# Sums of edge blocks added two visits late, attention and denominators in one product, and the cell's blocks in new places

## The diff under test

It has three parts. In both stages that sum edges, VectorE adds the result of the visit before the last (`add_older`) ahead of writing the new mask; before, it added the result of the last visit (`add_last`) behind the mask. Attention's product of 128 columns and the denominators' product of 4 columns become one product of 132 columns, whose results lie in three PSUM banks and are read by three instructions in place of one. In the cell, the second and third block take other places among TensorE's products, and the third and fourth block other places in VectorE's program.

```diff
-        kvb = m.sb("kvb", [P, KT, P], F32)
-        ksb = m.sb("ksb", [P, KT, HPT], F32)
+        heads = m.sb("heads", [P, KT, HW], F32)
+        kvb, ksb = heads[:, :, 0:P], heads[:, :, P:HW]
...
-        den = pa[1][:, 0:TPG * KT * HPT].rearrange("p (j b h) -> p j b h", j=TPG, b=KT)
+        att_banks = [(bank[:, 0:n * HW].rearrange("p (o c) -> p o c", o=n), first, n)
+                     for bank, first, n in ((pcf[:, 0, :], 0, 3), (pcf[:, 1, :], 3, 3), (pa[1][:, :], 6, 2))]
...
-                pe.sem_inc(summed, 1)
+                pe.sem_inc(summed, 2)
...
-                        pe.wait_ge(added, v + 1)
+                        pe.wait_ge(added, v + 2)
...
-                    for j in range(TPG):
-                        for b in range(KT):
-                            ins = pe.matmul(pc[:, j, b * P:(b + 1) * P],
-                                            qphi[:, b, j * P:(j + 1) * P], kvb[:, b, :],
+                    for bank, first, n in att_banks:
+                        if first == 2 * 3 and not (isinstance(g, int) and g == 0):
+                            pe.wait_ge(h_done, FT * (g - 1) + 4)
+                        for o in range(n):
+                            j, b = divmod(first + o, KT)
+                            ins = pe.matmul(bank[:, o, :], qphi[:, b, j * P:(j + 1) * P], heads[:, b, :],
                                             start=True, stop=True, skip_group_check=True)
...
-                    for j in range(TPG):
-                        for b in range(KT):
-                            ins = pe.matmul(den[:, j, b, :], qphi[:, b, j * P:(j + 1) * P], ksb[:, b, :],
-                                            start=True, stop=True, skip_group_check=True)
...
-                        pe.wait_ge(rec_done, 2 * g + 3)
+                        pe.wait_ge(attn_done, g + 2)
...
-                def add_last(v):
-
-                    t = dve.snap(last, min_val=0, max_val=RT - 1)
+                def add_older(v, done):
+
+                    t = dve.snap(older, min_val=0, max_val=RT - 1)
                     dve.wait_ge(summed, v + 1)
                     dve.wait_ge(added, v + 1)
                     red = keep["red"][:, bass.ds(t, 1), :].rearrange("p a d -> p (a d)")
-                    was = seg[:, bass.ds((v + 1) % 2, 1), 0:RW].rearrange("p a d -> p (a d)")
-                    dve.tensor_tensor(red, was, red, ALU.add).then_inc(added, 1)
+                    was = seg[:, bass.ds(v % 2, 1), 0:RW].rearrange("p a d -> p (a d)")
+                    dve.tensor_tensor(red, was, red, ALU.add).then_inc(done, 1)
+
+                def add_rest(done):
+
+                    add_older(dve.snap(visit), added)
+                    dve.reg_mov(older, last)
+                    dve.reg_add(visit, visit, 1)
+                    add_older(dve.snap(visit), done)
...
                     with dve.Fori(0, visits):
                         v = dve.snap(visit)
+                        add_older(v, added)
                         t = dve.snap(tile, min_val=0, max_val=RT - 1)
                         dve.scalar_tensor_tensor(
                             hot[:, bass.ds(v % 2, 1), :, :].rearrange("p a c n -> p (a c) n"),
...
-                        add_last(v)
+                        dve.reg_mov(older, last)
                         dve.reg_mov(last, tile)
...
                 def attention(g):
...
-                    dve.tensor_tensor(attn.rearrange("p j (h c) -> p (j h) c", c=HD),
-                                      pc[:, :, :].rearrange("p j (h c) -> p (j h) c", c=HD),
...
+                    for bank, first, n in att_banks:
+                        ins = dve.tensor_tensor(by_head[:, first:first + n, :, :],
+                                                bank[:, :, 0:P].rearrange("p o (h c) -> p o h c", c=HD),
+                                                rec[:, first:first + n, :].unsqueeze(3)
+                                                .broadcast_to([P, n, HPT, HD]), ALU.mult)
...
# the cell: TensorE's program of a slot (the waits on added and summed and add_older as above)
+                    hidden_new(g, u, 1)
                     if present(g, 1):
                         segment(super_c(i, u, 1))
-                    hidden_new(g, u, 1, after=present(g, 1))
-                    reset_gate(g, u, 1)
+                    reset_gate(g, u, 1, after=present(g, 1))
                     input_new(g, u, 1)
+                    if present(g, 2):
+                        segment(super_c(i, u, 2))
                     if not final(g):
-                        counts(g + 1, g)
+                        counts(g + 1, g, after=present(g, 2))
                     update_gate(g, u, 1)
                     if not final(g):
                         messages(g + 1)
-                    if present(g, 2):
-                        segment(super_c(i, u, 2))
-                    if not final(g):
-                        relations(g + 1, after=present(g, 2))
+                        relations(g + 1)
                     if present(g, 3):
                         segment(super_c(i, u, 3))
...
# the cell: VectorE's program of a slot
+                    segment(g, u, i, 2)
                     candidate(g, 1)
-                    segment(g, u, i, 2)
+                    segment(g, u, i, 3)
                     blend(g, u, 1)
-                    segment(g, u, i, 3)
                     if not final(g):
                         low_r(g + 1)
```

More of the change, by code:

```diff
@@ L54 @@
 HPT = P // HD
+HW = P + HPT
 NE = 8
@@ L422, in mix_phase @@
         bq, g1, n1b, b1 = (col[:, 0:KT], col[:, KT:2 * KT], col[:, 2 * KT:3 * KT], col[:, 3 * KT:])
-        kvb = m.sb("kvb", [P, KT, P], F32)
-        ksb = m.sb("ksb", [P, KT, HPT], F32)
-        rec = m.sb("rec", [P, TPG, KT, HPT], F32)
+        heads = m.sb("heads", [P, KT, HW], F32)
+        kvb, ksb = heads[:, :, 0:P], heads[:, :, P:HW]
+        rec = m.sb("rec", [P, TPG * KT, HPT], F32)
         edge_a = [m.sb(f"edge_a{u}", [P, QA, 3, SC], I32) for u in range(2)]
@@ L688, in attend @@
                     wait(pe, end, END * (g - 2) + 1)
-                    for j in range(TPG):
-                        for b in range(KT):
-                            ins = pe.matmul(pc[:, j, b * P:(b + 1) * P],
-                                            qphi[:, b, j * P:(j + 1) * P], kvb[:, b, :],
+                    for bank, first, n in att_banks:
[4 more added lines that the diff above has]
+                            ins = pe.matmul(bank[:, o, :], qphi[:, b, j * P:(j + 1) * P], heads[:, b, :],
                                             start=True, stop=True, skip_group_check=True)
                             after_segment(ins, after and j == 0 and b == 0)
-                    if not (isinstance(g, int) and g == 0):
-                        pe.wait_ge(h_done, FT * (g - 1) + 4)
-                    for j in range(TPG):
-                        for b in range(KT):
-                            ins = pe.matmul(den[:, j, b, :], qphi[:, b, j * P:(j + 1) * P], ksb[:, b, :],
-                                            start=True, stop=True, skip_group_check=True)
                     ins.then_inc(nd_mm, 1)
@@ L908, in _ @@
                 last = dve.alloc_register("dve_last")
+                older = dve.alloc_register("dve_older")
                 dve.reg_mov(visit, 0)
                 dve.reg_mov(last, 0)
+                dve.reg_mov(older, 0)
                 dve.sem_inc(added, 1)
                 dve.memset(zero, 0.0)
-                dve.memset(kvb[:, :, :], 0.0)
-                dve.memset(ksb[:, :, :], 0.0)
-                dve.memset(seg[:, 1, 0:RW], 0.0)
+                dve.memset(heads[:, :, :], 0.0)
+                dve.memset(seg[:, :, 0:RW], 0.0)
                 for r in range(2):
@@ L1009, in attention @@
                     dve.wait_ge(nd_mm, g + 1)
-                    dve.tensor_scalar(rec[:, :, :, :], den, DEN_EPS, None, ALU.add).then_inc(rec_done, 1)
+                    for bank, first, n in att_banks:
+                        ins = dve.tensor_scalar(rec[:, first:first + n, :], bank[:, :, P:HW], DEN_EPS, None,
+                                                ALU.add)
+                    ins.then_inc(rec_done, 1)
                     dve.wait_ge(rec_done, 2 * g + 1)
-                    dve.reciprocal(rec[:, :, :, :], rec[:, :, :, :]).then_inc(rec_done, 1)
+                    dve.reciprocal(rec[:, :, :], rec[:, :, :]).then_inc(rec_done, 1)
                     dve.wait_ge(rec_done, 2 * g + 2)
-                    dve.tensor_tensor(attn.rearrange("p j (h c) -> p (j h) c", c=HD),
-                                      pc[:, :, :].rearrange("p j (h c) -> p (j h) c", c=HD),
-                                      rec[:, :, :, :].rearrange("p j b h -> p (j b h)").unsqueeze(2)
-                                      .broadcast_to([P, TPG * KT * HPT, HD]), ALU.mult
-                                      ).then_inc(attn_done, 1)
```

(35 more changed lines are left out.)

## The program it belongs to

```python
xn = _layernorm(x, axis=-1)
# recurrent cell: messages summed over edges
msg = h[edge_src] + relvectors[edge_rel]
red = jax.ops.segment_sum(msg, edge_dst, num_segments=h.shape[0])
return _gru_cell(red, h, w_ih, w_hh, b_ih, b_hh)
...
# linear attention, then a feed-forward block of 1024
kv = jnp.einsum('blhd,blhe->bhde', k_phi, v)
k_sum = k_phi.sum(axis=1)
z = 1.0 / (jnp.einsum('blhd,bhd->blh', q_phi, k_sum) + 1e-06)
out = jnp.einsum('blhd,bhde,blh->blhe', q_phi, kv, z)
...
x = x + gnn(xn, src, dst, edge_type_16) + mix(xn)
x = x + ffn(_layernorm(x))          # eight experts, dense, gated
```

## Baseline

| | |
|---|---|
| median of 3 runs | 4426.13 us (4420.55 to 4428.63) |
| profiled execution | 4427.02 us, span 4425.2 us |
| busy: TensorE, VectorE, ScalarE, GpSimd | 91%, 61%, 44%, 37% |

### Its profile

How to read it: one execution, slowest core, us unless ns; L and a number is a source line. 1 busy time by engine, 2 the same in 40 slices (tenths; PEclk the granted TensorE clock), 3 DMA queues, 4 the chain that set the end, 5 groups by cost and what they waited for, 6 DMA issues and landing times. The chain is left out here.

```text
span 4425.2 us, 76184 instructions
## 1 busy us (share of the span) xinstructions
PE 4025.3 (91%) x21942; PEld 3171.2 (72%) x21943; DVE 2700.6 (61%) x6335; ACT 1961.0 (44%) x3120; POOL 1631.6 (37%) x1572
## 2 busy tenths in 40 slices
PE   0698899999999999879998969999999999999999
PEld 0355566666666666557776758888888888888888
DVE  8555455556655656557676757565656565666655
ACT  5444222222222222132222327666666666666666
POOL 2455477777777777555665500000000000000000
PEclk9999899999999999989999979999999999999999
DMA  7665344444443444345544421000000000000000
GB/s 238 210 199 189 115 129 130 128 129 129 131 131 119 130 122 124 93 146 153 153 153 129 148 80 51 13 18 20 10 20 11 20 10 20 11 20 10 20 11 17
DMA packets 249732, 407.99 MB, mean 92 GB/s; under 512 B 42456, under 2 KB 185120, under 8 KB 249504
## 3 DMA queue, kind: packets, MB, share of 16 engines
q0 software_dynamic: 75072, 205.10, 15.7%
q1 hardware_dynamic: 171584, 195.78, 13.8%
q10 hardware_dynamic: 2848, 4.19, 0.3%
HBM read 326.03 MB, written 78.91 MB: 92 GB/s over the span
## 5 line engine op out<-in xcount | busy, mean ns | idle before, releaser
L568 POOL DMA_INDIRECT mix_msg<-xn_pairs,mix_edge_b x1000 | 1030.4, 1030 | 357.7 <-issue 328.9
L2101 DVE TENSOR_TENSOR moe_act_lo<-moe_act,moe_act_hi 128x512 fp32r<-128x512 f32 (+1 forms) x800 | 539.7, 682 | 531.6 <-ACT moe_act_hi L1969 529.1
L1969 ACT ACTIVATE moe_act<-moe_ps_h,moe_shift,moe_scale 128x512 f32<-128x512 f32 (+1 forms) x800 | 618.2, 773 | 412.8 <-PE moe_ps_h L1820 371.7
L1969 ACT ACTIVATE moe_act_hi<-moe_ps_h,moe_shift,moe_scale 128x512 fp32r<-128x512 f32 (+1 forms) x800 | 611.2, 764 | 0.0
L1264 POOL DMA_INDIRECT gru_msg<-xn_pairs,gru_edge x364 | 377.7, 1038 | 302.6 <-issue 119.0
L1820 PE MATMUL moe_ps_y<-moe_w_hi,moe_act_hi 128*128 128x256 f32 x1568 | 440.8, 281 | 6.0 <-DVE moe_x L2107 3.2
L1820 PE MATMUL moe_ps_y<-moe_w_lo,moe_act_hi 128*128 128x256 f32 x1568 | 437.9, 279 | 0.0
L1820 PE MATMUL moe_ps_y<-moe_w_hi,moe_act_lo 128*128 128x256 f32 x1568 | 437.4, 279 | 0.0
L602 PE MATMUL mix_ps_seg<-mix_msg,mix_hot 128*128 128x272 f16 x1428 | 347.1, 284 | 66.5 <-DVE mix_hot L949 48.4
L2114 DVE SCALAR_TENSOR_TENSOR moe_x<-moe_ps_y,moe_gate,moe_x 128x256 f32<-128x256 f32 x784 | 325.3, 477 | 127.1 <-PE moe_ps_y L1820 127.0
L760 PE MATMUL mix_ps_pc<-mix_w,mix_h 128*128 128x256 f32 x1600 | 358.0, 379 | 0.5 <-issue 0.3
(11 more groups left out here) (244 smaller groups left out, 7875.0 us busy)
## 6 DMA issues: line engine op xcount, KB each, us to landing
mix_msg<-xn_pairs,mix_edge_b POOLq DMA_INDIRECT x1000
xn_turned<-mix_xT SPq DMA_DIRECT2D x26, 512.0 KB, 3.7
mix_xT<-xn_turned SPq DMA_DIRECT2D x26, 512.0 KB
mix_xn<-xn_rows SPq DMA_DIRECT2D x25, 512.0 KB, 4.4
gru_xT<-xn_turned SPq DMA_DIRECT2D x25, 512.0 KB, 3.7
gru_raw<-in_x SPq DMA_DIRECT2D x25, 512.0 KB, 4.4
gru_raw<-mid_rows SPq DMA_DIRECT2D x25, 512.0 KB, 5.6
all_rows<-gru_raw SPq DMA_DIRECT2D x25, 512.0 KB, 3.2
```

The lines of the kernel that those rows point to most:

```text
L568: pool.indirect_dma_start(msg[c.ring][:, k, 0:2 * D], None, d["pairs"], bass.IndirectOffsetOnAxis(edge[c.u][:, c.q, 0, k:k + 1], 0)).then_ ...
L1969: ins = act.activation(t[:, b, 0:tiles * P], p_h[l][b][:, 0:tiles * P], ACT.Relu, scale=scale[:, l, c:c + 1], bias=shift[:, l, c:c + 1])
L2101: dve.tensor_tensor(act_lo[l][e % 2][:, b, 0:tiles * P], act_f[l][:, b, 0:tiles * P], act_hi[l][e % 2][:, b, 0:tiles * P].bitcast(F32), AL ...
```

## Measured

The kernel now needs 2.5% less time.

After the change the kernel takes 4313.64 us (median of 4 runs, 4312.62 to 4317.49) against 4425.41 us before: 0.975 of the time before, interval 0.9733 to 0.9767.

A forecast was written before the change was run, and what follows sets the result against it. The prediction took GpSimd's nearly back-to-back gathers to bound the attention stage and TensorE's mask waits to be recoverable in the cell. Attention 18, keys 4 and cell 32 us sum to 54 us, so 4372 us, range 4345 to 4398 us.

The forecast's parts named there:

- The mechanism of the late sum: Stages that sum edges: two visits late, VectorE's sum mostly waits for nothing, so masks come earlier; mask waits were 48.4 and 44.0 us.
- Direction: Whole kernel: faster with chance 0.93, within 0.2% with 0.04, slower with 0.03.
- the attention stage: Attention: GpSimd's nearly back-to-back gathers leave some 15 us slack, TensorE running closer behind the last gather maybe 5; forecast 18 us.
- The pass over keys: Pass over keys and values ahead of attention: a gain of about 4 us.
- The cell: Recurrent cell: GpSimd has room, so mask waits shrink from 44.0 to about 12 us, a gain of 32 us.
- its strongest rival: Cell: VectorE's earlier block work makes TensorE wait 3 us more in 24 slots (72 us), 4444 us; slower overall 0.03.
- The experts: Expert stage, from about 2640 us on: not touched by the change, no gain counted.
- The product's own work: Attention: 400 denominator passes (47.7 us) go, 132 columns add about 3% of 49.9 us; most turns into waits for gathers.

## Afterwards

### Why the prediction was too small

The main cause of the gain is the late sum. It alone takes the kernel from 4421.69 to 4345.75 us (ratio 0.9828), 76 of the 112 us. Before, VectorE wrote a mask and then stood until TensorE had done the visit before, with its bias, gate and norm work queued behind; TensorE, once done, stood for that work. VectorE's waits for TensorE's visits in the three stages came to 273.6 us before and to 63.3 us with the late sums alone. The new places in the cell then add some 19 us (4326.49 us without the product), and the product some 13 us (4313.64 us). The kernel before was measured at 4421.69 to 4425.41 us in three series, so these parts add up to the 112 us only within 4 us.

The mechanism of the late sum was right. What failed is its price, and one term put at nothing: the forecast counted a stop of VectorE only as TensorE's waits for masks, 4 us in the pass over keys and 32 us in the cell, where 19.7 and 52.4 us were gained; and it took the experts for untouched, where 19.4 us were gained.

**Direction and the attention stage: right, the size in part by luck.** The forecast said that gathers issued by GpSimd, about 1.03 us each with gaps of 0.30 us, end this stage, and that of some 90 us of TensorE's time only 18 us of slack would be gained. Measured: 22.6 us. GpSimd's idle time ahead of its 1000 gathers fell by just as much, and the gathers took as long; before:

```profile
L568 POOL DMA_INDIRECT mix_msg<-xn_pairs,mix_edge_b x1000 | 1030.4, 1030 | 357.7 <-issue 328.9 <-PE mix_ps_pc L760 13.1 <-PE mix_ps_pb L747 7.7
```

and after:

```profile
L570 POOL DMA_INDIRECT mix_msg<-xn_pairs,mix_edge_b x1000 | 1030.1, 1030 | 335.1 <-issue 320.5 <-PE mix_ps_pb L745 5.2 <-PE mix_ps_pa L745 4.0
```

In 600 us of the stage 135 of GpSimd's 136.8 us of idle time are then fixed gaps. In every run looked at, the stage was 7 to 12 us shorter than GpSimd's busy and idle time over its 1000 gathers (1388.1 before, 1365.2 after). TensorE became 48.6 us less busy (1301.97 to 1253.39), and its waits for gathers grew from 10.0 to 38.2 us, as forecast; its waits for masks, which the forecast let shrink, stayed (48.4 to 50.8 us). The luck is that two errors met: the late sums alone gave 32.8 us here, nearly twice the forecast, and the product, forecast to change little, took part of it back (below). With the product alone TensorE was busy 39.5 us less and the stage only 5.1 us shorter, but there the freed time went mostly into waits for masks (48.4 to 76.9 us).

**The pass over keys: mis-sized, 4 us forecast, 19.7 us measured.** The forecast counted mask waits alone, 4 of the 48.4 us, and in the trace none of these lie in this stage. It left out that a block can have two visits: ten blocks of this stage have. There VectorE waited, up to 1.6 us, for the visit it had just released, and its bias and phi (the keys' feature map, which TensorE multiplies next) came late. These ten make 14.9 of the 29.3 us that TensorE waited for phi; the other waits were 0.2 to 0.8 us each, and in part such short ones remain (after the change 5.3 us for phi and 5.0 us for masks). The waits of TensorE for phi in this stage (total, times, longest) before:

```profile
PE mix_ps_pc L652 <- DVE mix_h L975: 29.3, 49, 1.8
```

and after:

```profile
PE mix_ps_pc L654 <- DVE mix_h L981: 5.3, 19, 0.3
```

With the late sums alone the stage took 325.2 us, so this is theirs.

**The cell: mis-sized, 32 us forecast, 52.4 us measured.** The mask waits fell as forecast, from 44.0 to 7.9 us. The rest is mostly the busy time of TensorE, 649.04 to 634.80 us for the same products. A stop can also cost the clock, as this one did before, in TensorE's timeline:

```profile
2049.60 0.40 PE L1290 MATMUL gru_ps_seg<-gru_msg,gru_hot 128*128 128x272 f16 x1 [3.36 <-DVE gru_hot L1561]
...
2051.76 0.63 PE L1336 MATMUL gru_ps_gate<-gru_x_lo,gru_w_hi 128*128 128x512 f32 x1
...
2053.44 0.39 PE L1336 MATMUL gru_ps_gate<-gru_x_hi,gru_w_hi 128*128 128x512 f32 x1
```

and the stretches behind the wait, before (length, then busy us and count of TensorE, its weight loads, VectorE, ScalarE and GpSimd, then TensorE's granted clock, the DMA share and GB/s):

```profile
2049.60:2052.60 3.00, 3.00 (x11) 2.21 (x12) 2.08 (x4) 0.00 (x0) 1.89 (x2) 0.50 0.29 87
2052.60:2056.00 3.40, 3.40 (x16) 2.79 (x15) 1.70 (x2) 0.00 (x0) 2.64 (x3) 0.96 0.83 233
```

After a wait of 3.36 us the clock was granted at 0.50, 1.2 GHz, for 3 us, and a gate product took 0.63 us instead of 0.39 us. Over the middle of the cell, the granted clock was 0.98 in 580 us before:

```profile
1930.00:2510.00 580.00, 534.08 (x3007) 432.51 (x3006) 404.28 (x679) 163.63 (x263) 335.78 (x324) 0.98 0.48 147
```

and full after:

```profile
1890.00:2470.00 580.00, 570.35 (x3287) 462.81 (x3286) 441.57 (x739) 178.89 (x289) 345.12 (x339) 1.00 0.51 158
```

The Trainium skill, page "TensorE: Matmul & The Clock Gate", section "Part 1: The HAM clock gate", says that the default state is throttled and that activity releases the throttle; the stretch at 0.50 behind the wait agrees. The clock is not the whole of it. With the late sums alone the granted clock was full in the middle of the cell as well (1.00), and TensorE was busy 641.37 us: 7.7 of the 14.2 us came together with the clock. The other 6.6 us came with the new places, at a clock that was full already; why stays open.

The forecast gave the new places no gain and named them as its strongest rival, 3 us more of waiting in each slot. With the places alone the cell took 738.9 us against 738.4, neither a loss nor a gain: 6 us less of mask waits, 14.2 us of a new wait. On top of the late sums the same places gave 16.7 us; VectorE's waits for TensorE's visits in the cell were 76.3 us with the places alone and 2.6 us with both.

**The experts: missed, 0 forecast, 19.4 us measured.** "Not touched" was wrong in effect. The product of 132 columns takes 162 instructions out of TensorE's program ahead of the experts, and with that their loop stands elsewhere among the blocks in which code is fetched. The experts' products behind which TensorE stood, before:

```profile
L1820 PE MATMUL moe_ps_h<-moe_f_hi,moe_w_hi 128*128 128x512 f32 (+1 forms) x800 | 322.5, 403 | 20.1 <-issue 16.0 <-DVE moe_w_lo L2030 2.0 <-DVE moe_f_lo L2036 2.0
```

and after:

```profile
L1843 PE MATMUL moe_ps_h<-moe_f_hi,moe_w_hi 128*128 128x512 f32 (+1 forms) x800 | 320.8, 401 | 4.1 <-DVE moe_w_lo L2053 2.0 <-DVE moe_f_lo L2059 2.0
```

Ten stops, 16.0 us, were gone. Before, TensorE's instruction queue moved 129 packets, nine of them in each of ten rounds of the loop; after, 38, and none between about 2840 and 4290 us. With 162 other instructions put back the packets were 129 and the stops 15.0 us again; with 256 put in, there were 39 packets and no such stops. The three runs in which TensorE's program kept its old length (late sums, places, both) all had 129 packets and took 1785 to 1787 us for the experts. The Trainium skill, page "Runtime: NRT & Kernel Launch", section "Instruction fetch mechanics", says that code is fetched in blocks of 16 KiB, 256 instructions, and that a taken branch to a block outside the two that are held has to fetch it first. On the block the runs agree: 129 packets are 2.11 MB, 16 KB each, and 256 instructions more restored the good case where 162 had broken it. On the two blocks they do not: after the change a round of the loop, with over 1600 products and weight loads (10302 of each in the stage's 25 groups, two groups in a round), ran with no packet at all. Only these three positions of the loop were tried.

**The product's own work: no gain, as forecast, and even a loss in its stage.** The forecast let the pace of the gathers take nearly all that the product saves. With the late sums in place, the attention stage took 1346.4 and 1350.0 us without the product and 1354.2, 1356.6 and 1357.4 us with it, though TensorE was some 30 us less busy. The gathers were 1022 and 1024 ns each without it, 1030 and 1031 ns with it, which over 1000 gathers is about that difference. What makes a gather longer was not tried, and the product alone on the kernel before did not show it (1026 against 1030 ns); this stays open.

### What to carry to other kernels

An in-order engine that must collect a result should collect the one that is already there: put the collection a step later and ahead of the new work, and look for what else stood behind the wait. Before counting a saving on one engine, check what else paces the stage, here GpSimd with a gather every 1.34 us and, where sums were still collected one visit late, VectorE's masks: 39.5 us less of TensorE's work bought 5.1 us. A change that shortens an engine's program moves every loop behind it, so compare the packets of the instruction queue, and the stretches that the change does not touch.

### What was not expected of the hardware

- A loop of the same instructions ran 19 us faster or slower in ten rounds by where it stood in TensorE's program: nine packets of code in each round, with a stop of about 1.6 us, or none.
- Moving that loop by 162 instructions broke the good case; moving it by 256 did not.
- A semaphore increment as an instruction of its own takes TensorE 0.17 to 0.18 us: 162 of them made a stop of 29.8 us, 256 one of 44.2 us.
- Part of what a wait costs comes behind it: after 3.36 us of waiting the granted clock was 0.50 for 3 us. In the cell TensorE's busy time fell by 14 us with the waits, 7.7 us of it together with the clock.
